# A two-layer graph network kernel: the relation stage reads PSUM banks directly, and the first stage deals its slots anew

**Profiler page.** How to read it: one execution, slowest core, us unless ns; L and a number is a source line. 1 busy time by engine, 2 the same in 40 slices (tenths; PEclk the granted TensorE clock), 3 DMA queues, 4 the chain that set the end, 5 groups by cost and what they waited for, 6 DMA issues and landing times. The chain is left out here.

```text
span 3885.0 us, 52983 instructions
## 1 busy us (share of the span) xinstructions
PE 3090.5 (80%) x13631; PEld 1753.6 (45%) x13631; DVE 2715.4 (70%) x7654; ACT 1824.1 (47%) x4246; POOL 2347.6 (60%) x2356
## 2 busy tenths in 40 slices
PE   0587879999988457778547999858888888888887
PEld 0354655655555223334224666534444444444443
DVE  3587768766666347877623655649999989989896
ACT  0354556655556247778402444434444444444442
POOL 0533777777777577774057777315666666666664
PEclk9898889999999669989856999989999999999999
DMA  6997354544443348877554677653343443434342
GB/s 44 328 380 263 117 192 139 160 134 140 136 142 119 86 116 248 251 241 245 177 37 126 193 212 207 174 165 103 106 119 110 121 122 114 125 112 125 117 123 69
DMA packets 516740, 605.95 MB, mean 156 GB/s; under 512 B 124145, under 2 KB 330055, under 8 KB 514500
## 3 DMA queue, kind: packets, MB, share of 16 engines
q1 hardware_dynamic: 441284, 481.90, 40.3%
q0 software_dynamic: 75264, 121.82, 12.5%
HBM read 327.32 MB, written 260.18 MB: 151 GB/s over the span
## 5 line engine op out<-in xcount | busy, mean ns | idle before, releaser
L1950 PE MATMUL rg_p_msg<-rg_of_rel,keep_wrel 128*128 128x512 f32 x1568 | 782.0, 601 | 0.1
L1745 POOL DMA_INDIRECT rg_far<-tab_delta,rg_at_edge x392 | 385.5, 983 | 452.3 <-issue 323.0
L858 POOL DMA_INDIRECT fi_xd<-in_x,keep_dst_at x392 | 404.7, 1032 | 299.7 <-issue 113.4
L1537 POOL DMA_INDIRECT g_x<-tab_x,keep_at x392 | 380.2, 970 | 284.1 <-POOLq L1423 164.9
L1786 DVE SCALAR_TENSOR_TENSOR rg_of_rel<-rg_p_kind,rg_hT 128x512 f32<-128x512 f32 x784 | 532.5, 681 | 1.8 <-ACT rg_hT L1893 1.8
L1758 POOL DMA_INDIRECT out<-rg_res,rg_ends x392 | 400.6, 1022 | 167.2 <-issue 142.9
L865 POOL DMA_INDIRECT tab_aug<-keep_numbers,keep_place x392 | 389.0, 992 | 176.9 <-issue 119.2
L1272 POOL DMA_INDIRECT g_x<-tab_aug,keep_src_at x392 | 387.4, 988 | 150.9 <-issue 115.2
L1889 ACT ACTIVATE rg_h<-rg_y,rg_shift,rg_scale 128x128 f32<-128x128 f32 x784 | 312.3, 481 | 338.0 <-DVE rg_shift L353 338.0
L742 ACT ACTIVATE fi_h<-fi_xd,fi_shift,fi_scale 128x128 f32<-128x128 f32 x392 | 161.4, 482 | 344.9 <-DVE fi_shift L731 343.0
L742 ACT ACTIVATE fi_h<-fi_y,fi_shift,fi_scale 128x128 f32<-128x128 f32 x784 | 320.2, 480 | 0.1
(11 more groups left out here) (243 smaller groups left out, 6349.9 us busy)
## 6 DMA issues: line engine op xcount, KB each, us to landing
tab_aug<-in_x_aug SPq DMA_DIRECT2D x50, 1031.2 KB, 15.2
fi_y<-in_x SPq DMA_DIRECT2D x196, 256.0 KB, 3.0
out<-fi_res SPq DMA_DIRECT2D x196, 256.0 KB
g_wide<-g_weight SPq DMA_DIRECT2D x196, 256.0 KB
tab_xd<-fi_xd SPq DMA_DIRECT2D x98, 256.0 KB, 3.3
tab_xs<-g_x SPq DMA_DIRECT2D x98, 256.0 KB, 3.7
tab_x1f<-g_x1f SPq DMA_DIRECT2D x98, 256.0 KB, 4.2
tab_x<-g_x1e SPq DMA_DIRECT2D x98, 256.0 KB, 4.4
```

The lines of the kernel that those rows point to most:

```text
L858: eng.indirect_dma_start(xd[s][:, j, :], None, inp["x"][:, :], bass.IndirectOffsetOnAxis(ap=keep["dst_at"][:, at:at + 1], axis=0)).then_in ...
L1537: eng.indirect_dma_start(x[s][:, j, :], None, tab["x1"][:, :], bass.IndirectOffsetOnAxis(ap=keep["at"][:, at:at + 1], axis=0)).then_inc(ga ...
L1745: eng.indirect_dma_start(far[u][:, j, :], None, tab["delta"][:, :], bass.IndirectOffsetOnAxis(ap=at_edge[u][:, j:j + 1], axis=0)).then_inc ...
L1950: last = eng.matmul(p_msg[u][:, :], keep["wrel"][:, r, :], of_rel[:, r, :], start=(r == 0), stop=(r == R - 1))
```

**Starting point.**

| what | value |
|---|---|
| time, median of 3 runs | 3888.01 us (3887.78 to 3891.43) |
| the profiled execution | 3886.76 us, its span 3885.0 us |
| busy, share of the span | PE 80%, DVE 70%, POOL 60%, ACT 47% |
| granted TensorE clock over the span | 0.922 |
| first stage: units stored, 100 to 400 us | 40 of 196 (the others by 1300 us) |
| relation stage | from about 2620 us to the end |

**Reference program.**

```python
# N = 100000 nodes, 128 numbers each; E = 50000 edges, sorted by dst; 8 relations
h = maximum(layernorm(x), 0)
x = x + gnn_ref(h, src, dst, edge_weight, ...)      # two attention layers, then @ Wm + bm
h = maximum(layernorm(x), 0)
# second network, relational:
xw  = einsum('ni,rio->rno', h, W)                   # W[r] = sum_b comp[r, b] * basis[b]
msg = xw[edge_type, src]
cnt = segment_sum(ones, edge_type * N + dst)
agg = segment_sum(msg / maximum(cnt, 1)[seg], dst)
out = agg + h @ root + bias
x   = x + where(out >= 0, out, alpha * out)
```

**Change tried.** In the relation stage the relation numbers and segment flags are loaded by a transfer that repeats its source row on all 128 partitions, so the two spreading matmuls go. The transposed source rows get two PSUM banks of their own, which `relation` reads without a copy, and the scan reads the message bank without a copy; ScalarE's copies of both go. In the first stage the slots are dealt by `slots_of`: trios 0 to 19 hold two gathered blocks and one unit, later ones one and two, and every fourth of them and the last hold three units. Eight of the 50 table pieces are copied from ScalarE's queue during the edge-table stage.

```diff
--- before.py
+++ after.py
@@ -278,6 +278,12 @@
             eng.dma_start(tab["end"][NB, :, :], no_edge[:, :]).then_inc(stored, 16)
             eng.dma_start(tab["at"][NB, :, :], no_edge[:, :]).then_inc(stored, 16)
             eng.wait_ge(stored, 7 * 16)
+
+        @block.scalar
+        def _(eng):
+            eng.wait_ge(loaded, 80)
+            for k in range(EARLY_PIECES):
+                copy_rows(eng, keep, inp, tab, k)
 
         @block.vector
         def _(eng):
@@ -756,18 +762,34 @@
 PLACES = 5
 UNITS = 2 * NB
 PIECES = 50
+EARLY_PIECES = 8
+
+
+def slots_of(t):
+
+
+    if t < PLACE_FROM:
+        return "ddn"
+    return "nnn" if t == NB - 1 or (t - PLACE_FROM) % 4 == 3 else "dnn"
+
+
+SLOTS = "".join(slots_of(t) for t in range(NB))
 
 
 def slot_block(n):
 
 
-    return n // 3 if 0 <= n < STEPS and n % 3 == 0 else None
+    return SLOTS[:n].count("d") if 0 <= n < STEPS and SLOTS[n] == "d" else None
 
 
 def slot_unit(n):
 
 
-    return 2 * (n // 3) + n % 3 - 1 if 0 <= n < STEPS and n % 3 > 0 else None
+    return SLOTS[:n].count("n") if 0 <= n < STEPS and SLOTS[n] == "n" else None
+
+
+def block_slot(b):
+    return next(n for n in range(STEPS) if slot_block(n) == b)
 
 
 def copy_rows(eng, keep, inp, tab, k):
@@ -827,7 +849,7 @@
                     eng.wait_ge(gathered[s], 64 * (b // XD + 1))
                     eng.dma_start(tab["xd"][b, :, :], flat(xd[s])).then_inc(spilled[s], 16)
                 if n % 3 == 1:
-                    for k in range(3 * t, min(3 * t + 3, PIECES)):
+                    for k in range(EARLY_PIECES + 3 * t, min(EARLY_PIECES + 3 * t + 3, PIECES)):
                         copy_rows(eng, keep, inp, tab, k)
                 if n == 45:
                     counts_after(eng, ct, inp)
@@ -848,25 +870,35 @@
 
         @block.gpsimd
         def _(eng):
-            for b in range(NB):
+            def gather(b):
                 s = b % XD
                 if b >= XD:
-                    eng.wait_ge(h_ready, 3 * (b - XD) + 1)
+                    eng.wait_ge(h_ready, block_slot(b - XD) + 1)
                     eng.wait_ge(spilled[s], 16 * (b // XD))
                 for j in range(J):
                     at = b * J + j
                     eng.indirect_dma_start(
                         xd[s][:, j, :], None, inp["x"][:, :],
                         bass.IndirectOffsetOnAxis(ap=keep["dst_at"][:, at:at + 1], axis=0)).then_inc(gathered[s], 16)
-                if b == PLACE_FROM:
+
+            def place(at):
+                eng.indirect_dma_start(
+                    tab["aug"].rearrange("n (k a) -> (n k) a", a=1),
+                    bass.IndirectOffsetOnAxis(ap=keep["place"][:, at:at + 1], axis=0),
+                    keep["numbers"][:, at:at + 1].bitcast(m.fp32), None,
+                    bounds_check=N * AW - 1, oob_is_err=False).then_inc(placed, 16)
+
+            for t in range(NB):
+                for n in range(3 * t, 3 * t + 3):
+                    b = slot_block(n)
+                    if b is not None:
+                        gather(b)
+                if t == PLACE_FROM:
                     eng.wait_ge(keep["aug_copied"], 16 * PIECES)
-                first = PLACES * (b - PLACE_FROM)
-                for at in range(max(first, 0), min(first + PLACES, TILES) if b < NB - 1 else TILES):
-                    eng.indirect_dma_start(
-                        tab["aug"].rearrange("n (k a) -> (n k) a", a=1),
-                        bass.IndirectOffsetOnAxis(ap=keep["place"][:, at:at + 1], axis=0),
-                        keep["numbers"][:, at:at + 1].bitcast(m.fp32), None,
-                        bounds_check=N * AW - 1, oob_is_err=False).then_inc(placed, 16)
+                if t >= PLACE_FROM:
+                    first = PLACES * (t - PLACE_FROM)
+                    for at in range(first, min(first + PLACES, TILES) if t < NB - 1 else TILES):
+                        place(at)
             eng.wait_ge(placed, 16 * TILES)
 
         @block.vector
@@ -1673,23 +1705,23 @@
         x, own, far = two("x", [128, 2 * J, F]), two("own", [128, J, F]), two("far", [128, J, F])
         y = two("y", [128, 2 * J, F])
         y_own = two("y_own", [128, J, F])
-        kinds = two("kinds", [2, BE], bf16)
-        h, hT = m.sb("h", [128, 2 * J, F]), two("hT", [128, 2, BE])
+        kinds = two("kinds", [128, 2, BE], bf16)
+        h, hT = m.sb("h", [128, 2 * J, F]), two("hT", [128, BE])
         of_rel = m.sb("of_rel", [128, R, BE])
-        message, agg = m.sb("message", [128, BE]), two("agg", [128, BE])
+        agg = two("agg", [128, BE])
         low, res = m.sb("low", [128, J, F]), two("res", [128, J, F])
         norm = Norm(m, 128, 2 * J)
-        p_hT = m.ps("p_hT", [128, BE])
-        p_kind = [m.ps(f"p_kind{u}", [128, BE]) for u in range(2)]
+        p_hs = [m.ps(f"p_hs{u}", [128, BE]) for u in range(2)]
+        p_hd = m.ps("p_hd", [128, BE])
         p_msg = [m.ps(f"p_msg{u}", [128, BE]) for u in range(2)]
-        p_same, p_o = m.ps("p_same", [128, BE]), m.ps("p_o", [128, J, F])
+        p_o = m.ps("p_o", [128, J, F])
         names = ("at_loaded", "ends_loaded", "x_loaded", "rows_loaded", "gathered", "scattered", "y_ready",
-                 "var_ready", "log_ready", "guess_ready", "scale_ready", "h_ready", "hT_ready", "hT_copied", "hd_ready", "hd_copied",
-                 "kind_ready", "of_rel_ready", "msg_ready", "same_ready", "msg_copied", "agg_ready", "o_ready", "res_ready",
+                 "var_ready", "log_ready", "guess_ready", "scale_ready", "h_ready", "hT_ready", "hd_ready", "hd_copied",
+                 "of_rel_ready", "msg_ready", "agg_ready", "o_ready", "res_ready",
                  "rows_left", "y_kept", "sync_go", "pool_go", "start", "step_n", "step_s", "step_o")
         (at_loaded, ends_loaded, x_loaded, rows_loaded, gathered, scattered, y_ready, var_ready, log_ready,
-         guess_ready, scale_ready, h_ready, hT_ready, hT_copied, hd_ready, hd_copied, kind_ready, of_rel_ready, msg_ready, same_ready,
-         msg_copied, agg_ready, o_ready, res_ready, rows_left, y_kept, sync_go, pool_go, start, step_n, step_s, step_o) = (
+         guess_ready, scale_ready, h_ready, hT_ready, hd_ready, hd_copied, of_rel_ready, msg_ready,
+         agg_ready, o_ready, res_ready, rows_left, y_kept, sync_go, pool_go, start, step_n, step_s, step_o) = (
             m.pool_sems(27, 2) if n == "gathered" else m.pool_sems(29, 2) if n == "scattered" else
             m.slots(n) if n in DMA_SEMS else m.sem(n) for n in names)
 
@@ -1714,9 +1746,9 @@
                     eng.wait_ge(gathered[u], nth(64, b, u))
                     load_at(b + 2, u)
                 if on(1):
-                    eng.wait_ge(msg_ready, b)
+                    eng.wait_ge(agg_ready, b)
                     eng.sem_inc(sync_go, 1)
-                    eng.dma_start(kinds[v][:, :], tab["kinds"][:, bass.ds((b - 1) * BE, BE)]).then_inc(rows_loaded[v], 16)
+                    eng.dma_start(kinds[v][:, :, :], tab["kinds"][:, bass.ds((b - 1) * BE, BE)].partition_broadcast(128)).then_inc(rows_loaded[v], 16)
                 if on(2):
                     eng.wait_ge(rows_left, b - 1)
                     eng.sem_inc(sync_go, 1)
@@ -1770,6 +1802,7 @@
             ln, ls, lo = Link(eng, step_n, 4), Link(eng, step_s, 4), Link(eng, step_o, 2)
             eng.sem_inc(y_ready, 1)
             eng.sem_inc(res_ready, 2)
+            eng.sem_inc(agg_ready, 2)
             eng.memset(agg[1][:, BE - 1:BE], 0.0).then_inc(start, 1)
             eng.wait_ge(start, 1)
 
@@ -1781,16 +1814,15 @@
                 def relation(r):
                     if on(2):
                         if r == 0:
-                            eng.wait_ge(hT_copied, b - 1)
-                            eng.wait_ge(kind_ready, b - 1)
-                        eng.scalar_tensor_tensor(of_rel[:, r, :], p_kind[u][:, :], float(r), hT[u][:, 0, :],
+                            eng.wait_ge(hT_ready, b - 1)
+                            eng.wait_ge(rows_loaded[u], nth(16, b - 2, u))
+                        eng.scalar_tensor_tensor(of_rel[:, r, :], kinds[u][:, 0, :], float(r), p_hs[u][:, :],
                                                  ALU.is_equal, ALU.mult).then_inc(of_rel_ready, 1)
 
                 def sums():
                     if on(3):
-                        eng.wait_ge(msg_copied, b - 2)
-                        eng.wait_ge(same_ready, b - 2)
-                        eng.tensor_tensor_scan(agg[v][:, :], p_same[:, :], message[:, :], agg[u][:, BE - 1:BE],
+                        eng.wait_ge(msg_ready, b)
+                        eng.tensor_tensor_scan(agg[v][:, :], kinds[v][:, 1, :], p_msg[v][:, :], agg[u][:, BE - 1:BE],
                                                ALU.mult, ALU.add).then_inc(agg_ready, 1)
 
                 def scales(k):
@@ -1889,18 +1921,13 @@
                         last = eng.activation(h[:, g, :], y[v][:, g, :], ACT.Relu,
```

(27 more changed lines are left out.)

**Predicted.** The prediction took GpSimd to set the pace in the relation stage and, once placing starts, in the first stage. It summed -5 us for the relation stage and -15 us for the first to -20 us: 3868 us, range 3830 to 3903.

**Outcome.** The edit cost 1.2% of the run time.

The changed kernel took 3940.09 us (median; 3924.93 to 3945.61) against 3889.72 us for the kernel before on the same chip: a ratio of 1.0116 (95% interval 1.0079 to 1.0152), 50 us slower. The profiled execution, the slowest of its four runs, has a span of 3943.8 us, 58.8 us above the 3885.0 us of before.

What follows compares the result with a forecast made beforehand.

Steps and rivals of the forecast that it cites:

- GpSimd sets the pace of the relation stage: Relation stage: GpSimd needs 12.7 us a block, 7.9 us busy and 4.8 us in gaps and waiting for its scatter.
- the saved copies: Relation stage: VectorE's 0.52 us wait a block for ScalarE's message copy goes, mostly becoming a longer wait for gathered rows.
- the size of the load's delay: Relation stage: the repeated source may lengthen the scatter's landing; 0.2 us a scatter in the case for slower.
- its case for slower: Early copies hold up edge tables' stores, doubled gathers wait, broadcast loads delay each scatter 0.2 us: 3905 us; slower 0.23.
- trio 20 coming sooner: First stage: eight pieces copied sooner and lighter trios for TensorE bring trio 20 forward by some 15 us.
- TensorE's price: First stage: TensorE's share rises from 10.3 to about 11.1 us a trio, at 1.3 us a block, 4.5 us a unit.
- the limit: First stage, once placing starts: GpSimd's 11.4 us a trio falls to 10.2 us, so the limit only moves to TensorE.

**Why the prediction was wrong.**

**The main cause.** The kernel became 1.2% slower because in the relation stage a load of 256 KB a block, which repeats its source row on 128 partitions, is under way at the same time as GpSimd's scatter and delays its landing. GpSimd waits for that landing before it goes on, and it is the engine that sets the pace of the stage. Its wait rose from 2.37 to 3.24 us a block, over the stage from 220.5 to 301.8 us, and the stage became 70.9 us longer. Three kernels show it, all measured beside the kernel before at 3896.9 us. With the load cut to its two rows (2 KB, which leaves zeros on the other partitions) and all else as changed, the kernel took 3865.7 us. With the full load added alone to the kernel before, it took 4008.9 us. With the full load in the changed kernel, but issued after the scatter had landed, it took 3871.0 us and the wait was 2.37 us again.

**Right: GpSimd sets the pace of the relation stage.** The prediction added up eight transfers, their gaps and the wait for the scatter to 12.7 us, the whole of a block. What the saved copies brought bears it out. VectorE's wait of 0.52 us a block for ScalarE's message copy is gone, and with the small load its wait for the gathered rows went from 0.66 us a block (56.9 / 86) to 1.3 us (111.7 / 85), all of it lost again. That kernel took 3865.7 us, the kernel with the first stage changed alone and the relation stage of before 3866.0 us. As forecast, the direct PSUM reads and the two matmuls fewer turned into a longer wait elsewhere.

**Wrong, and decisive: the size of the load's delay.** The prediction saw that the load "may lengthen the scatter's landing", but counted the relation stage at -5 us, at most +25 us, and gave the delay 0.2 us a block in its case for slower, whose 3905 us is 35 us short of the 3940 us measured. The delay was 0.87 us a block. The failed step is this term: no price was worked out for the load. A price stood in the rows of before: when the DMA engines were full, in the first stage, they moved 384 GB/s, and 262,144 bytes at that rate are 0.68 us, an estimate. In an engine's loop without slack that is 67 us over 98 blocks, which is the right size. The mean share of the DMA engines in the relation stage, 0.41, could not have shown it: it is a mean over the block, and the load came in the one stretch that GpSimd was waiting out.

The Trainium skill, "DMA: Bandwidth & Descriptors", section "Issuing engines are not separate DMA queues", says that transfers run on the same 16 DMA engines and interleave, whichever engine issued them. The traces are in line with it: the load came from SyncE's queue and the scatter from GpSimd's, and in one block of each kernel GpSimd waited 3.46 us after its last scatter with the load beside it and 2.27 us with the load issued after the landing.

**Wrong in its reason: the first stage.** The forecast was 15 us, from trio 20 coming sooner (the stage works in trios, three slots each, and there GpSimd begins to write into the copied table). The first stage alone brought 31 us (0.9921 of before, interval 0.9904 to 0.9939), and in another way. That the changed kernel's trace has the next stage 14.8 us sooner, just the forecast, is luck: it starts there at 1287.6 us, and at 1276.7 to 1280.5 us in the three other runs with the same first stage. The edge tables' stores were held up while the early copies ran: one of them took 41.3 us to issue instead of 16.9 us, and the first stage starts at 122.3 us instead of 99.1 us. Trio 20 did not come sooner: GpSimd's first write into the table starts at 383.8 us instead of 352.8 us, with 41 blocks gathered by then instead of 21. What paid is the stretch behind it, where the prediction expected the limit to move to TensorE and nothing to be won. Results stored from 800 to 1100 us (VectorE busy us, units of 512 rows in brackets; granted TensorE clock, DMA share, GB/s), the kernel before, then the changed one:

```profile
800.00:1100.00 300.00, 35.76 (x52) 0.94 0.45 138
```
```profile
800.00:1100.00 300.00, 45.28 (x66) 1.00 0.49 155
```

GpSimd made 236 transfers in both. Dealt by three blocks to four trios they serve 66 units instead of 52, and TensorE, busy 300.0 of 300.0 us at a granted clock of 1.00, keeps that pace: 300 us for 66 units, at 2.25 units a trio, are 10.2 us a trio. The prediction had about 11.1 us. It took TensorE's 10.3 us of busy time per old trio as its need, but that was read in a stretch where TensorE also waited and its mean granted clock was 0.94; how much of the difference is the clock was not separated. So the step that failed here is TensorE's price, not the limit it named: the limit did move. In the changed kernel GpSimd's last transfer of the stage starts at 1197.9 us instead of 1269.7 us, but TensorE works on without a pause (busy us of PE, PEld, DVE, ACT, POOL; clock, DMA share, GB/s):

```profile
1200.00:1250.00 50.00, 50.00 (x290) 32.82 (x288) 38.97 (x139) 33.16 (x85) 0.00 (x0) 1.00 0.33 111
```

That is why of GpSimd's 72 us only 14.8 us show in the start of the next stage. Whether the early copies help or hurt by themselves was not tried.

**In sum:** the prediction had -15 us for the first stage and -5 us for the relation stage. The first stage alone brought -31 us. The relation stage cost 71 us by the traces, and 81 us by the times (50 us lost in all and 31 us won); the two differ by no more than the spread of the runs, 21 us from the lowest to the highest of the changed kernel.

**What to carry to other kernels.**

When one engine's loop fills the whole period, look for every transfer that will be under way while that engine waits for its own to land, and price it at no less than its bytes over the rate that full DMA engines reach (here 0.68 us, where 0.87 and 1.22 us were measured); the mean DMA share does not clear it. Trading engine work for DMA bytes was free here only when the bytes travelled at another time: the kernel with the same load issued after the landing stood at 0.9941 of the kernel before, with the load beside the scatter at 1.0116. And taking work or waits off an engine that is not the one setting the pace bought nothing here: with the direct PSUM reads and the small load the kernel took 3865.7 us, without them 3866.0 us.

**What the runs showed of the hardware.**

A load of 256 KB that repeats 2 KB of source on 128 partitions delayed the landing of an indirect scatter under way by 0.87 us a block in one kernel and by 1.22 us in another (3.24 and 3.59 us against 2.37 us), where its bytes at the full rate seen here (384 GB/s) would take 0.68 us, an estimate. The nearer to the last scatter the load was issued, the longer the wait: 2.9 us at 1.0 to 1.7 us ahead of it and about 3.6 us at 0.1 to 0.3 us ahead, with the small load 2.3 to 2.5 us throughout. Issued after the landing it cost no wait (2.37 us). VectorE's masked multiply took 681 ns with its relation numbers in bf16 from SBUF and its data from PSUM, and 681 ns with the relation numbers in fp32 from PSUM and its data from SBUF; the scan took 1280 ns with its flags in bf16 from SBUF and its data from PSUM, and 1283 ns the other way round in fp32. So exchanging the two memories between the operands changed neither instruction measurably here.
